# Attention and expert block: 64-row products of a head pair in one stretch, maxima turned by VectorE and DMA

## The diff under test

- M, N and S: of a pair n the order on TensorE was S0 S1 M0 M1 (of the next pair), A, M2 M3 S2, V, N, Q, K. It is now M0 S0 S1 M1 S2 M2 M3 (in some pairs M0 behind S0), A, K, Q, V.
- The maxima are split by VectorE into two bfloat16 parts, turned by its 32x32 transpose and laid as rows into `shift` by four small DMAs of SyncE's queue. TensorE's transposes and ScalarE's copy are gone. `shift` and `top_row` are bfloat16. In S0 the maxima product comes last instead of first.
- Exponentials have one buffer for a pair, where they had two; two more slots for outputs lie in the room that this frees.
- SyncE's DMAs follow a turn table of their own. Banks and the turns of the last pairs and the first expert chunks are changed, and the first expert products go ahead of the last pair's weighted sums.

```diff
-PSLOT = 2
-OSLOT = 6
+OSLOT = 8
-F0 = PAIRS + 0.2
+F0 = PAIRS - 0.82
 PE_TURN
-           "Q": [(1, -1.26)], "K": [(1, -1.08)], "V": [(1, -1.32)],
-           "M": [(1, -0.82), (1, -0.8), (1, -0.45), (1, -0.43)], "N": [(1, -0.27)],
-           "S": [(1, 0.0), (1, 0.09), (1, 0.59)], "A": [(1, 1.22), (1, 1.3), (1, 1.38)],
-           "P": [(2, 2.47)], "O": [(4, 8.86)], ...
+           "K": [(1, -1.34)], "Q": [(1, -1.27)], "V": [(1, -1.13)],
+           "M": [(1, -1.0), (1, -0.8), (1, -0.69), (1, -0.67)],
+           "S": [(1, 0.02), (1, 0.11), (1, 0.22)], "A": [(1, 0.36), (1, 0.45), (1, 0.54)],
+           "P": [(2, 2.355)], "O": [(4, 8.7)], ...
+SP_TURN = {"N": [(1, -0.44)], "B": [(4, 5.82), (4, 5.83), (4, 6.35), (4, 6.48)]}
+SHORT = [n for n in range(2, PAIRS) if n % NPAIR in (2, 3, 4, 6, 7)]
+LAST_PE = {**{("M", CH * n): n - 0.95 for n in SHORT}, ...
-        S_DOUBLE, M_DOUBLE = (0, 1, 0), (2, 0, 2, 1)
+        S_DOUBLE, M_DOUBLE = (0, 2, 0), (1, 1, 2, 1)

+                def rows_in(gp):
+                    after(sp, att["turned"], gp)
+                    after(sp, att["scored_t"], 3 * (gp - 2) + 2)
+                    for b in range(P // PART):
+                        row = shift[0:1, gp % 2, b * PART:(b + 1) * PART]
+                        dst = bass.AP(row.tensor, row.offset, [[PART * row.ap[0][0], 4], [P, CH], [1, PART]])
+                        sp.dma_start(dst, nmax_t[b * PART:b * PART + 4 * CH, :]).then_inc(row_in[gp % 2], 16)

-                def shifts(gp):
-                    bank = double_of("M", CH * gp + CH - 1)[:, 0, :]
-                    after(pe, att["maxed"], CH * gp + CH - 1)
...
-                    for c in range(CH):
-                        ins = nc.tensor.matmul(bank[0:DK + 1, c * P:(c + 1) * P], nmax[:, gp % 2, c:c + DK + 1], ident_r[:, :],
-                                               start=True, stop=True)
-                    ins.then_inc(att["shift_tr"], 1)

                 def scores_t(n):
                     if j == 0:
-                        after(pe, att["shifted"], gp)
...
+                        after(pe, row_in[gp % 2], gp // 2, 16 * P // PART)
...
+                        ins = less_maxima(False, True)
                     else:
+                        less_maxima(True, False)

                 def up(w, n):
                     if n == 0:
-                        after(pe, att["exped"], 3 * PAIRS - 1)
-                        after(pe, att["maxed"], CH * PAIRS - 1)
+                        after(pe, att["exped"], 3 * PAIRS - 4)
+                        pe.wait_ge(mid["gu_lo"], len(SPLIT) - 1)
+                    if n == 1:
+                        after(pe, att["exped"], 3 * PAIRS - 2)
+                    if n == NSH + 5:
                         pe.wait_ge(mid["gu_lo"], len(SPLIT))

-                def shift_out(gp):
-                    after(act, att["shift_tr"], gp)
...
                 def exps(n):
                     if j == 0:
-                        after(act, att["weighed"], gp - PSLOT)
-                        after(act, att["summed"], gp - PSLOT)
+                        after(act, att["weighed"], gp - 1)
+                        after(act, att["summed1"], gp - 1)
+                    if j == 2:
+                        after(act, att["summed"], gp - 1)

+                def turn_maxima(gp):
+                    whole = nmax[:, :].rearrange("p (h c) -> p h c", h=2)
+                    part = nmax_2[:, 0:4 * CH].rearrange("p (h k c) -> p h k c", h=2, k=2)
+                    after(dve, att["maxed"], CH * gp + CH - 1)
+                    after(dve, att["turned"], gp - 1)
+                    nc.vector.tensor_copy(part[:, :, 0, :], whole).then_inc(att["parted0"], 1)
+                    after(dve, att["parted0"], gp)
+                    nc.vector.tensor_tensor(part[:, :, 1, :], whole, part[:, :, 0, :], ALU.subtract).then_inc(att["parted1"], 1)
+                    after(dve, att["parted1"], gp)
+                    after(dve, row_in[(gp - 1) % 2], (gp - 1) // 2, 16 * P // PART)
+                    nc.vector.transpose(nmax_t[:, :], nmax_2[:, :]).then_inc(att["turned"], 1)
```

More of the change, by code:

```diff
@@ L80 @@
-DVE_TURN = {"s": [(8, -3.5)], "c": [(8, -3.98)], "w": [(8 * NBLK, -3.94), (8 * NBLK, 0.77)],
-            "u": [(8 * NBLK, -3.9 + 0.01 * k) for k in range(3)], "x": [(8, -1.98)], "Q": [(1, -1.14)], "K": [(1, -0.93)], "V": [(1, -1.24)],
[4 rows of a table removed]
+PE_TURN = {"h": [(8 * NBLK, -4.65), (8 * NBLK, -0.69), (8 * NBLK, -0.44), (8 * NBLK, -0.3)], "c": [(8, -4.3)], "w": [(8 * NBLK, -4.035), (8 * NBLK, 0.66)], "b": [(8 * NBLK, -2.02)], "x": [(8, -2.3)],
[4 rows of a table added]
+ACT_TURN = {"t": [(8 * NBLK, -9)], "c": [(8, -4.24)],
+            "u": [(8 * NBLK, -3.98 + 0.01 * k) for k in range(7)],
+            "w": [(8 * NBLK, -3.975), (8 * NBLK, 0.74)], "b": [(8 * NBLK, -1.95)], "x": [(8, -2.24)],
+            "Q": [(1, -1.2)], "K": [(1, -1.27)], "E": [(1, 0.12), (1, 0.22), (1, 0.34)], "T": [(1, 0.63)],
+            "H": [(4, 6.5), (4, 6.56), (4, 7.5), (4, 7.56)], "Y": [(8, 8.76)], "L": [(8, 17.76)], "J": [(8, 17.9)], "X": [(8, 18.97)]}
@@ L86 @@
+DVE_TURN = {"s": [(8, -3.38)], "c": [(8, -4.22)], "w": [(8 * NBLK, -3.94), (8 * NBLK, 0.77)],
+            "u": [(8 * NBLK, -3.9 + 0.01 * k) for k in range(3)], "x": [(8, -2.2)], "Q": [(1, -1.15)], "V": [(1, -0.9)], "K": [(1, -1.24)],
[4 rows of a table added]
 POOL_TURN = {"r": [(8, -3.0)], "n": [(8, -2.9)], "u": [(8 * NBLK, -1.9 + 0.01 * k) for k in range(4)],
-             "W": [(1, -1.45)], "D": [(1, 0.57), (1, 0.8)], "C": [(4, 6.36), (4, 6.46), (4, 7.3), (4, 7.43)],
-             "B": [(4, 7.06), (4, 7.19), (4, 8.06), (4, 8.19)], "R": [(8, 16.1)], "U": [(8, 16.2), (8, 16.2), (8, 16.2), (8, 16.2)]}
+             "W": [(1, -1.69)], "D": [(1, 0.34), (1, 0.57)], "C": [(4, 6.2), (4, 6.33), (4, 6.92), (4, 7.05)],
+             "B": [(4, 7.18), (4, 7.31), (4, 7.82), (4, 7.95)], "R": [(8, 15.9)], "U": [(8, 16.0), (8, 16.0), (8, 16.0), (8, 16.0)]}
@@ L110 @@
             **{("fF", k): 0.3 + 0.05 * k for k in range(SPLITS)}, ("fC", 0): 3.1,
-            **{("fF", SPLITS + k): 6.7 + 0.9 * k for k in range(SPLITS)}, ("fC", 1): 11.7,
+            **{("fF", SPLITS + k): 6.7 + 0.9 * k for k in range(SPLITS)}, ("fC", 1): 13.2,
             **{("fF", 2 * SPLITS + k): 20.8 + 0.9 * k for k in range(SPLITS)}, ("fC", 2): 27.2,
             **{("fF", 3 * SPLITS + k): 38.8 + 0.4 * k for k in range(SPLITS)}, ("fC", 3): 41.9}
-LATE_POOL = {("B", PAIRS - 6): 1.2, ("B", PAIRS - 5): 2.4, ("R", NBLK - 2): 0.2, **{("U", CH * (NBLK - 2) + c): 4.4 + c for c in range(CH)}, ("R", NBLK - 1): 27.3,
+LATE_POOL = {**{("B", PAIRS - 8 + k): (1.85, 2.5, 3.5, 4.5)[k] for k in range(4)}, ("R", NBLK - 2): 0.2, **{("U", CH * (NBLK - 2) + c): 5.4 + c for c in range(CH)}, ("R", NBLK - 1): 27.3,
              **{("U", CH * (NBLK - 1) + c): 27.9 + 1.2 * c for c in range(CH)},
@@ L117 @@
              ("C", PAIRS - 1): 18.6, ("B", PAIRS - 2): 20.0, ("B", PAIRS - 1): 21.4}
[L119 to L123, removed]
@@ L132 @@
-FIRST_DVE = {("s", 0): -4.9, ("n", 0): -4.8, ("u", 0): -4.7, ("u", 1): -4.6, ("x", 0): -4.5, ("c", 0): -4.4, ("w", 0): -4.3,
-             ("u", 2): -0.3, ("Q", 1): -0.25, ("K", 1): -0.2, ("V", 0): 0.74, ("V", 1): 0.75, ("V", 2): 1.74}
-FIRST_POOL = {("r", 0): -4.8, ("u", 0): -4.7, ("u", 1): -1.4, ("u", 2): -1.38, ("u", 3): -0.4}
+SHORT = [n for n in range(2, PAIRS) if n % NPAIR in (2, 3, 4, 6, 7)]
+LAST_PE = {**{("M", CH * n): n - 0.95 for n in SHORT}, ("Z", NBLK - 2): PAIRS - 1.36, **{("A", 3 * PAIRS - 3 + j): PAIRS - 0.7 + 0.02 * j for j in range(3)}}
@@ new lines @@
+LAST_ACT = {("H", PAIRS - 8): PAIRS - 1.5, ("H", PAIRS - 7): PAIRS - 1.44}
+LAST_DVE = {**{("V", n): n - 1.04 for n in SHORT}, ("X", NBLK - 2): PAIRS - 1.3, ("N", NBLK - 2): PAIRS - 1.1, ("G", NBLK - 2): PAIRS - 1.03}
+LAST_POOL = {}
+FIRST_PE = {("M", 0): -0.82, ("M", 1): -0.8, ("M", 2): -0.45, ("M", 3): -0.43,
+            ("b", 0): -4.35, ("x", 0): -4.5, ("c", 0): -4.4, ("w", 0): -4.3, ("Q", 0): -1.2, ("K", 0): -1.1,
+            ("Q", 1): -0.79, ("K", 1): -0.78, ("w", 1): -0.04, ("V", 0): -0.03, ("V", 1): -0.02}
@@ new lines @@
+FIRST_ACT = {("u", 0): -4.9, ("u", 1): -4.88, ("u", 2): -4.86, ("u", 3): -4.75, ("x", 0): -4.5, ("c", 0): -4.4,
+             ("b", 0): -4.35, ("w", 0): -4.3, ("u", 4): -0.9, ("u", 5): -0.89, ("Q", 1): -0.7, ("K", 1): -0.6, ("w", 1): -0.07, ("u", 6): -0.05, ("t", 0): 0.5}
+FIRST_DVE = {("M", 0): -0.8, ("M", 1): -0.7, ("M", 2): -0.44, ("M", 3): -0.34, ("T", 0): -0.335,
+             ("s", 0): -4.9, ("n", 0): -4.8, ("u", 0): -4.7, ("u", 1): -4.6, ("x", 0): -4.5, ("c", 0): -4.4, ("w", 0): -4.3,
+             ("u", 2): -0.15, ("Q", 1): -0.25, ("K", 1): -0.2, ("w", 1): -0.03, ("V", 0): -0.02, ("V", 1): -0.01}
@@ L175, in flamingo_block @@
         qk = sb("qk", [P, 2, 3 * BLK + KW], F32R)
-        probs = sb("probs", [P, PSLOT, 3, 2, BLK])
+        probs = sb("probs", [P, 3, 2, BLK])
+        spare = sb("spare", [P, 2 * HD + D + 2 * P])
```

(96 more changed lines are left out.)

84 lines of the change are left out of this document (33 added, 51 removed), and 10 rows, old and new, of tables (DVE_TURN, PE_TURN).

## What the kernel has to compute

```python
# x, ctx: (8, 256, 128); 16 heads of 64; 128 learned memory keys beside 256 context keys
q = (layernorm(x) @ wq + bq);  k = concat(ctx @ wk + bk, mk);  v = concat(ctx @ wv + bv, mv)
scores = einsum('bhsd,bhtd->bhst', q, k) / 8
attn = softmax(scores, axis=-1)
x = x + tanh(g_xattn) * (einsum('bhst,bhtd->bhsd', attn, v) @ wo + bo)
h = layernorm(x)
# 8 experts, top 2, and a shared SwiGLU
x = x + tanh(g_ffn) * (sum_e combine[:, e] * ((silu(h @ wg[e]) * (h @ wu[e])) @ wd[e]) + shared(h))
```

## Where the time went without the edit

| what | value |
|---|---|
| time, median of 3 | 507.86 us |
| profiled execution: its own time, its span | 509.5 us, 507.6 us |
| TensorE products busy | 491.7 us, 97% of the span |
| VectorE, ScalarE, GpSimd busy | 349.8, 289.2, 355.6 us |
| granted TensorE clock, mean | 0.997 |
| chain that ended last, TensorE's share | 80% |
| 60 us from 160 us on: TensorE, VectorE, ScalarE, GpSimd busy | 59.49, 40.41, 33.79, 45.84 us |
| S of one pair and of the next begin | 208.55 us, 218.61 us |
| first S block: maxima products (L600), then L604 begin | 208.55, 208.89 us |
| second S block: L600, L614, then M (L574) begin | 209.59, 209.82, 210.54 us |
| third S block: L600, L614 begin | 214.43, 214.67 us |
| DMA r_bc<-recip, issue to landing, median | 3.8 us |
| TensorE's longest sum of waits in the pairs (L574 for the low part of K, L1034) | 2.8 us in 9 waits |

### Profiler output for the unedited kernel

One profiled execution on the slowest core, in us unless ns is written; L12 is line 12 of the kernel. 1 busy time (PEld: TensorE's weight loads), 2 busy tenths in 40 slices (PEclk: granted clock), 3 DMA queues, 4 the chain that ended last, 5 costly groups with the idle time before them and its releaser, 6 DMA issues.

```text
span 507.6 us, 9325 instructions
## 1 busy us (share of the span) xinstructions
PE 491.7 (97%) x3463; PEld 352.9 (70%) x3467; DVE 349.8 (69%) x628; ACT 289.2 (57%) x429; POOL 355.6 (70%) x280
## 2 busy tenths in 40 slices
PE   7899999999999999999999999999999999998997
PEld 5666766667676666767666676767667777787885
DVE  3665668557566765766785577777989769668762
ACT  3454556554673655566465655655676674465553
POOL 3263657794498579749866993984999786865663
PEclk9899999999999999999999999999999999999999
DMA  8600000500320150041007303203700610000000
GB/s 289 174 0 2 2 1 9 77 0 1 52 34 2 13 71 1 1 58 28 1 3 133 93 1 47 37 3 49 113 1 1 77 29 0 1 21 1 1 23 21
DMA packets 19517, 18.66 MB, mean 37 GB/s; under 512 B 3224, under 2 KB 14608, under 8 KB 19472
## 3 DMA queue, kind: packets, MB, share of 16 engines
q1 hardware_dynamic: 18272, 15.95, 18.3%
q10 hardware_dynamic: 1200, 2.12, 1.3%
HBM read 8.62 MB, written 1.05 MB: 19 GB/s over the span
## 4 chain that ended last, share of the span: by engine, by line
PE 80%; DVE 7%; DMA 4%; issue 3%; ACT 3%; POOL 1%; SPq 0%; DVEq 0%; ACTq 0%; POOLq 0%
PE double L700 11%; PE bank_o L637 10%; PE double L546 8%; PE double L614 8%; PE double L574 7%; PE bank_o L630 6%; PE double L559 5%; PE bank_o L724 5%; PE double L600 5%; PE double L604 4%; PE bank_o L663 3%; PE bank_s L651 3%; DMA probs<-in_L_xattn_mk 2%; PE double L585 2%; DMA r_bc<-recip 2%
## 5 line engine op out<-in xcount | busy, mean ns | idle before, releaser
L1056 DVE TENSOR_REDUCE nmax<-double 128x2 fp32r<-128x768 f32 x128 | 116.5, 952 | 60.4 <-PE double L574 60.4
L862 ACT ACTIVATE probs<-double 128x1024 f32<-128x1024 f32 x96 | 95.9, 1025 | 41.8 <-PE double L614 31.9
L1331 POOL TENSOR_TENSOR psum_keys<-probs 128x1024 f32<-128x1024 f32 x32 | 76.3, 2385 | 34.1 <-PE bank_s L651 17.3
L1335 POOL TENSOR_TENSOR psum_keys<-psum_keys,probs 128x1024 f32<-128x1024 f32 x32 | 76.8, 2401 | 21.3 <-ACT probs L862 18.2
L1380 POOL TENSOR_TENSOR qk<-ffn_work,qk 128x512 fp32r<-128x512 f32 x42 | 54.5, 1301 | 25.2 <-ACT qk L937 25.0
L1341 POOL TENSOR_TENSOR o_raw<-o_raw,r_bc 128x512 f32<-128x512 f32 x32 | 41.8, 1315 | 34.5 <-DMA r_bc<-recip 34.4
L637 PE MATMUL bank_o<-probs,v_sb 128*64 128x256 f32 x512 | 60.9, 379 | 0.0
L637 PEld LDWEIGHTS bank_o<-probs,v_sb 128*64 128x64 f32 x512 | 36.7, 137 | 32.1 <-issue 14.0
L869 ACT ACTIVATE o_raw<-bank_o 128x512 f32<-128x512 f32 x32 | 19.1, 598 | 69.1 <-PE bank_o L637 66.6
L614 PEld LDWEIGHTS double<-qk 64*128 64x128 f32 x768 | 54.6, 185 | 4.2
L614 PE MATMUL double<-qk 64*128 64x256 f32 x768 | 56.0, 277 | 0.0
(11 more groups left out here) (174 smaller groups left out, 895.3 us busy)
## 6 DMA issues: line engine op xcount, KB each, us to landing
r_bc<-recip SPq DMA_DIRECT2D x64, 128.0 KB, 3.8
x_tok<-in_x SPq DMA_DIRECT2D x4, 256.0 KB, 5.4
ffn_work<-in_ctx SPq DMA_DIRECT2D x4, 256.0 KB, 8.4
out<-ffn_work SPq DMA_DIRECT2D x3, 256.0 KB, 2.3
ffn_work<-in_L_ffn_w_gate SPq DMA_DIRECT2D x1, 704.0 KB, 6.0
ffn_work<-in_L_ffn_w_up SPq DMA_DIRECT2D x1, 704.0 KB, 6.6
bv_room<-in_L_ffn_w_down SPq DMA_DIRECT2D x8, 88.0 KB, 3.6
probs<-in_L_xattn_wq_w ACTq DMA_DIRECT2D x1, 512.0 KB, 4.0
```

What stands on the lines that cost most here:

```text
L862: nc.scalar.activation(probs[:, gp % PSLOT, j, :, :], double_of("S", n)[:, :, :], ACT.Exp).then_inc(att["exped"], 1)
L1056: nc.vector.tensor_reduce(nmax[:, gp % 2, c:c + DK + 1:DK], double_of("M", n)[:, :, 0:T], axis=AX.X, op=ALU.max, negate=True).then_inc(att ...
L1331: nc.gpsimd.tensor_tensor(total, at[:, 0], at[:, 1], ALU.add).then_inc(att["summed1"], 1)
L1335: nc.gpsimd.tensor_tensor(total, total, at[:, 2], ALU.add).then_inc(att["summed"], 1)
```

## A guess before measuring

TensorE was taken to bound the attention part, at about 10.06 us a pair. 507.9 us less 17.5 for removed transposes and joined stretches, plus 3 for new waits, gave about 493 us, 484 to 503 eight times in ten; faster 0.87.

## On the chip

New time over old: 1.0893, so slower.

The changed kernel takes 553.74 us (552.77 to 554.54, four runs), the kernel before, beside it, 507.88 us (507.63 to 509.84). The ratio is 1.0893 (95% interval 1.0857 to 1.0929): 45.9 us slower.

What follows compares the result with a forecast made beforehand.

Steps and rivals of the forecast that it cites:

- three small operations a pair: On VectorE: the change gives it three small operations a pair, for which it has room; no time was set for them.
- strongest way to lose: SyncE's queue behind a broadcast waiting for GpSimd, or late rows: TensorE waits 0.8 us a pair, ending near 519 us; slower 0.10.
- The landing: Row DMAs for the maxima: the nearest transfer lands in 3.8 us by the table.
- they should just fit: Row DMAs start some 6 us into a pair, are wanted some 10 us in, and land in 3.8 us.
- The transposes: On TensorE: removing the four transposes of the maxima saves 0.29 us a pair; ScalarE's copy goes too, off the path.
- The joined stretch: On TensorE: two stretches of 64-row products a pair become one; one exit and one entry fewer save 0.2 to 0.3 us.
- a wait for a maximum at the fourth score product: On TensorE: the fourth score product waits for a maximum of 0.952 us, within the 0.1 us a pair of new waits.
- all new waits: On TensorE: waits for the first exponential's bank and for a maximum give back 0.1 us a pair, 3 us.
- The other wait of that estimate: The third transposed score block needs the bank the first exponential (1.025 us) empties; within the 0.1 us a pair.
- The tail and the start, taken as neutral: The retimed tail was taken as neutral, adding nothing to the sum; the prediction gives no term for the start.
- 14.5: Gain counted on in the pairs: 17.5 us from transposes and joined stretch, less 3 us of new waits.

## Review

### Why the prediction was wrong

It forecast 493 us (484 to 503) and faster; measured were 553.7 us against 507.9 us, 8.9% slower.

**The main cause: three small VectorE operations that were not small.** The prediction gave VectorE three small operations a pair and said that it has room. Two of them, a cast and a subtraction of 8 columns between SBUF tiles, take 0.17 us alone, but in 20 of 32 pairs one of them stood until GpSimd's addition of 1024 columns was over, up to 2.4 us: 51.1 us instead of 10.9. Room on the engine was the wrong measure: it is the delay of the chain from the last maximum to the rows that counts. TensorE waited 32.9 us for late rows, and behind one such wait, of 1.59 us, its products ran at a granted clock of 0.51, the level of 1.2 GHz (1.64 us for twelve that take 0.90). With only these two replaced by three reductions with one SBUF input each, which ran 0.16 to 0.17 us in the middle of GpSimd's additions, the kernel took 521.45 us, so 32.3 of the 45.9 us were back.

The Trainium skill, SBUF — State Buffer, section "Who interferes with whom", says that VectorE and GpSimd share a pair of SBUF ports as an exclusive lock: a cast can hold or want it, a `tensor_tensor` with two SBUF inputs contends with GpSimd's reads, and a `tensor_reduce` on trn2 never does. The traces agree in all three: beside an addition that GpSimd had begun first, 2.35 us for the cast and 2.28 us for the subtraction; 0.16 to 0.17 us for the reductions.

**The queue.** The prediction named as its strongest way to lose that SyncE's queue stands behind a broadcast, or that the rows land late, and priced it at 0.8 us a pair, 26 us. Both happened. The queue was the smaller part: with the rows put ahead of two of four broadcasts alone, the kernel took 543.1 us, 10.7 us less; a wait of 7.2 us at the last pair went. Late rows in all cost TensorE 32.9 us, 1.03 us a pair, more than the price set, and for a cause that the prediction had not named. With the reductions and the new queue order together it took 514.75 us, and the rows were late once, by 3.2 us, at the last pair, where ten weight loads stand ahead of them in the queue. The landing was sized well: from the transpose to TensorE's start 3.3 us, four issues of 0.53 us included, against 3.8 us assumed. But the rows were said to start 6 us into a pair, and the held cast moved that by up to 2.2 us, more than "they should just fit" left.

**The transposes.** The prediction took 0.29 us a pair off TensorE for them, and that fits: between the first and the last S0 (a pair's first score block with keys on partitions) the kernel with the reductions and the new queue order took 336.4 us, the one with the transposes kept in the new order of products 344.9 us, a difference of 0.28 us a pair, in which ScalarE's copy and the float32r rows are contained; of the time it was 5.7 us.

**The joined stretch.** "One exit and one entry fewer save 0.2 to 0.3 us" holds only in the pairs where the first score product stands ahead of S0: 3.96 us against 2.69 + 1.50 = 4.19 us, neither with a wait in it. Where it stands behind S0, as in 20 of 32 pairs, the second score product waits in the stretch for the first one's maximum, and the stretch takes some 4.30 us or more. On average a pair's stretches took 4.31 us before and 4.49 us with the reductions and the new queue order. The prediction had put a wait for a maximum at the fourth score product and all new waits at 0.1 us a pair; the wait came at the second, some 0.3 us. The other wait of that estimate, of the third score block for the first exponential, was small: 1.5 us in three places. With the first product ahead in every pair most stretches became 3.96 us and the time did not change (ratio to the kernel before 1.012 against 1.011): TensorE then stood ahead of the stretch, and the time from the start of the values' products to the stretch grew from 28.1 to 39.6 us over all pairs. The saved switches went into a wait: before, the first two score blocks stood between the projections and the score products that need them, now only the values' products of 0.8 us do, and in the pair looked at ScalarE's copy of Q (0.69 us) ended 0.1 us before the score product began.

**The tail and the start, taken as neutral.** From the last pair's S0 to the end the changed kernel takes 153.3 us, 11.1 us more than before, 7.2 of them the late rows. With the reductions and the new queue order it is still 150.7 us, 8.6 more: its waits there are 3.2 us for the rows, 1.1 us for an exponential and 1.0 us for a gate's activation, and the products behind the first run slower (granted clock 0.54 from 369.1 to 372.5 us). With the transposes kept, so with no rows by DMA at all, it is 149.9 us, 7.7 more. So most of the loss in the tail is there whether or not rows are late. The first S0 starts 3.7 us later in the changed kernel, and 1.3 to 4.5 us later in the five others. The first values' products now stand ahead of it; how much of it is a loss was not measured by itself.

What stays open: with the reductions and the new queue order the kernel is 1.06% slower than before (0.75 to 1.36%). Between the spans that is 3.0 us at the start, 4.6 us gained in the pairs where the forecast counted on 14.5, and 8.6 us lost in the tail, 7.0 us together, but no run undid the retimed tail.

### What to carry to other kernels

Before work moves from TensorE to VectorE, look at what GpSimd runs at that moment, not at the busy shares: here a tiny operation took as long as GpSimd's large one, and when it feeds a chain its delay can count whole. Beside a busy GpSimd, try the same work as a reduction: a reduction was never held here, while the cast, though it too has only one SBUF input, was. Give small DMAs on which TensorE waits a place in the queue where nothing ahead of them can wait. And when fewer switches of shape are the aim, ask which consumers the products in between were hiding.

### What the runs showed of the hardware

A cast of 128 x 8 took 0.17 us, or up to 2.42 us beside GpSimd's addition of 128 x 1024 between SBUF tiles; a subtraction of the same size 0.17 us, or up to 2.38 us; each ended with that addition; a reduction of the same columns took 0.16 to 0.17 us in both cases, and the 32x32 transpose of 128 x 32 bfloat16 always 0.21 us. A small row DMA held SyncE's queue 0.52 us and landed 1.56 us after its issue began. Behind an idle time of 1.59 us TensorE's granted clock was 0.51, the level of 1.2 GHz, from 213.56 to 215.70 us, and 1.00 from 218 us on.
